# Another order of ScalarE's passes in the steps of a state scan

**Profile.** The page is one execution under the profiler, slowest core; times in us unless marked ns, Lnnn a source line. Parts: engine busy times, 40 slices in busy tenths (PEclk is TensorE's granted clock), DMA queues, the critical chain, the costliest instruction groups (busy, mean ns, idle before and its releaser), DMA issues. The chain is left out here.

```text
span 2426.6 us, 31211 instructions
## 1 busy us (share of the span) xinstructions
PE 2086.6 (86%) x8844; PEld 1227.7 (51%) x8844; DVE 1996.5 (82%) x5164; ACT 1727.6 (71%) x2341; POOL 1445.1 (60%) x1324
## 2 busy tenths in 40 slices
PE   6578988989888888989889898898898895799996
PEld 3234544544444444445445444444454552499982
DVE  7379999998998999999999989999994597733337
ACT  2288888888888888888888888888992542233346
POOL 3566986876877877879868868778776000000001
PEclk9779999999999999999989999999999997799996
DMA  2331221221211211212212212112112100103011
GB/s 70 130 72 38 49 57 25 57 57 25 61 42 38 61 44 38 59 37 50 57 22 60 57 25 60 42 39 51 34 23 54 30 0 2 37 1 81 1 46 34
DMA packets 221584, 107.16 MB, mean 44 GB/s; under 512 B 187733, under 2 KB 217485, under 8 KB 219978
## 3 DMA queue, kind: packets, MB, share of 16 engines
q1 hardware_dynamic: 221138, 104.52, 17.5%
q0 software_dynamic: 112, 0.53, 0.1%
q10 hardware_dynamic: 168, 0.12, 0.0%
HBM read 74.90 MB, written 30.21 MB: 43 GB/s over the span
## 5 line engine op out<-in xcount | busy, mean ns | idle before, releaser
L517 PE MATMUL n_ps_s<-s_u,s_tri 128*128 128x384 f32 (+1 forms) x2240 | 989.7, 530 | 152.8 <-DVE s_u L819 150.6
L819 DVE SCALAR_TENSOR_TENSOR s_u<-s_phi,n_bc,n_ps_s 128x192 f32<-128x192 f32 x2336 | 846.8, 401 | 91.3 <-PE n_ps_s L517 91.3
L809 DVE SCALAR_TENSOR_TENSOR s_u<-s_u,n_bc,n_ps_x 127x192 f32<-127x192 f32 x2336 | 847.5, 401 | 10.7 <-ACT s_u L605 4.8
L711 POOL TENSOR_TENSOR n_half<-s_u 127x384 f32<-127x384 f32 x584 | 581.1, 1001 | 260.4 <-DVE s_u L819 246.9
L588 ACT ACTIVATE s_phi<-n_ps_z 128x512 f32<-128x512 f32 x876 | 508.8, 595 | 153.5 <-PE n_ps_z L480 151.7
L517 PEld LDWEIGHTS n_ps_s<-s_u,s_tri 128*128 128x128 f32 (+1 forms) x2240 | 354.2, 196 | 397.6 <-issue 212.7
L600 ACT ACTIVATE s_u<-s_phi,s_eps 127x1024 f32<-127x1024 f32 x438 | 501.5, 1145 | 0.0
L605 ACT ACTIVATE s_u<-s_u 127x1024 f32<-127x1024 f32 x438 | 447.0, 1057 | 0.0
L480 PE MATMUL n_ps_z<-n_ad,n_z 96*128 96x256 bf16 (+3 forms) x1848 | 355.9, 288 | 35.6 <-ACT s_phi L588 17.8
L480 PEld LDWEIGHTS n_ps_z<-n_ad,n_z 96*128 96x128 bf16 (+3 forms) x1848 | 172.4, 102 | 369.0 <-issue 188.0
L715 POOL TENSOR_TENSOR n_half<-n_half 127x384 f32<-127x384 f32 x292 | 316.3, 1083 | 22.9
(11 more groups left out here) (206 smaller groups left out, 2377.8 us busy)
## 6 DMA issues: line engine op xcount, KB each, us to landing
n_z<-zc_scratch SPq DMA_DIRECT2D x876, 47.6 KB, 2.5
zc_scratch<-n_parts SPq DMA_DIRECT2D x54, 381.0 KB, 3.1
n_xg<-xi_scratch SPq DMA_DIRECT2D x14, 762.0 KB, 4.5
s_tw<-in_tw SPq DMA_DIRECT2D x8, 648.0 KB, 5.0
xi_scratch<-s_phi SPq DMA_DIRECT2D x3, 1152.0 KB, 4.2
xi_scratch<-s_u SPq DMA_DIRECT2D x3, 1152.0 KB, 8.2
p_ti<-in_ti SPq DMA_DIRECT2D x8, 432.0 KB, 3.9
s_low<-in_x SPq DMA_DIRECT2D x2, 864.0 KB, 8.7
```

Of the source, the lines that this page charges most:

```text
L517: nc.tensor.matmul(ps_s[0:ROWS + 1, i % 3, 0:2 * E], tri[0:n, :], xs[0:n, j % B, p * 2 * E:(p + 1) * 2 * E], start=True, stop=True).then_i ...
L711: p_.tensor_tensor(half[:, min(i, 1), :], x[:, 0:2 * E], x[:, 2 * E:4 * E], ALU.add).then_inc(halved, 1)
L809: ins = v_.scalar_tensor_tensor(by_gd(xs[0:ROWS, j % B, n * E:(n + 1) * E]), by_state(gs[0:ROWS, j % 2, :], n), scalar(j, ROWS, 0, n), by_ ...
L819: ins = v_.scalar_tensor_tensor(by_gd(xs[0:ROWS + 1, j % B, n * E:(n + 1) * E]), by_state(phi[0:ROWS + 1, j % PR, :], n), scalar(j, ROWS + ...
```

**Starting point.**

| what | value |
|---|---|
| median of 3 runs | 2430.09 us (2429.61 to 2430.39) |
| the profiled execution, its own time | 2428.44 us |
| its span in the profile | 2426.6 us |
| granted TensorE clock, mean | 0.933 of full speed |
| TensorE matmul busy | 2086.6 us (86%) |
| VectorE busy | 1996.5 us (82%) |
| ScalarE busy | 1727.6 us (71%) |
| GpSimd busy | 1445.1 us (60%) |

**Reference program.**

```python
dA = dlt[..., None] * A_log[None, :, :, None, :]
phi = jnp.exp(-jnp.cumsum(dA, axis=3))
dbx = dlt[..., None] * jnp.swapaxes(b, 2, 3)[:, :, None] * xs[..., None]
h = phi * jnp.cumsum(dbx / (phi + 1e-12), axis=3)
y = jnp.einsum('bkdln,bknl->bkdl', h, c) + Ds[None, :, :, None]
```

**Change tried.** In the step loop of ScalarE the same twelve passes stand in another order. Before, four Exps from PSUM stood together at the start of a step; after, each of the six but the first is followed by a logarithm or an exponential of 1024 columns. The order of every other engine, and every wait, is as before.

```diff
             for s_ in range(FROM, UNTIL):
                 j = s_ + 2
                 if real(j):
-                    for q in range(4):
-                        decay(j, q)
+                    decay(j, 0)
+                    decay(j, 1)
                     guard_log(j, 0)
+                    decay(j, 2)
+                    gain(j, 0)
+                    decay(j, 3)
+                    guard_log(j, 1)
                     decay(j, 4)
-                    guard_log(j, 1)
+                    gain(j, 1)
                     decay(j, 5)
-                    gain(j, 0)
                     guard_log(j, 2)
-                    gain(j, 1)
                     gain(j, 2)
```

**Forecast.** VectorE was taken to bound the state scan, with ScalarE close behind. Two waits of 0.38 us less 0.68 us of handovers, 0.1 us net, 18 times, gave 2430 - 2 = 2428 us, between 2418 and 2436.

**Effect.** New time over old: 0.9981, so close to no change.

| what | before | after |
|---|---|---|
| median | 2428.98 us (14 runs, 2425.67 to 2432.62) | 2425.04 us (14 runs, 2417.13 to 2428.92) |
| the profiled execution, its own time | 2428.44 us | 2419.17 us |
| its span in the profile | 2426.6 us | 2417.3 us |
| granted TensorE clock, mean | 0.933 | 0.934 |
| ScalarE busy | 1727.6 us (71%) | 1763.9 us (73%) |

The ratio of the times is 0.9981, 95% interval 0.9974 to 0.9988: faster by 0.19%, which is 4.6 us (2.9 to 6.3 us). The profiled execution is 9.3 us faster, more than the median. Single executions of one kernel lie up to 12 us apart, so its rows show where time moves, and the ratio shows how much.

The account below looks back on a forecast made before the run.

Parts of the forecast that it names:

- The place and the path: ScalarE, late for TensorE before the softplus in each of 18 groups, holds VectorE 2.53 us; about 2 us gained in all.
- VectorE as the pace: State scan: VectorE's multiply from PSUM holds 846.8 us and waits 91.3 us for TensorE; ScalarE is close behind, not the bound.
- The waits that go: Before each group's softplus, two Exp waits for TensorE's bank refill go, 0.38 us each: 0.27 us idle plus 0.11 us lost overlap.
- The handovers that come: Four times a step a ScalarE pass reads what the pass just before wrote, estimated 0.17 us each, 0.68 us a step.
- The net per softplus: Before each softplus two waits of 0.38 us go and 0.68 us of handovers comes: 0.1 us net gain.
- 18 groups: ScalarE is late for TensorE once in each of 18 groups, at the softplus; 0.1 us net, 18 times, about 2 us.
- The rival that was named: TensorE held at the fourth and fifth bank fill by a late Exp, each group's stall 0.5 us longer: 2439 us; slower had 0.17.

**Why the forecast came out right, and which term was mis-sized.**

The forecast was 2428 us, 2 us less than the 2430 us of the kernel before; measured is a gain of 4.6 us (2.9 to 6.3), 2425.04 against 2428.98 us (the 2430 us is the median of three runs, the 2428.98 us that of 14). The place and the path were right, the size was under half.

The main cause: without the two waits between its Exps, ScalarE begins the next group's softplus 0.19 us earlier in 17 of 146 steps, and VectorE stands behind that softplus. At equal granted clock such a step of VectorE shrank from 19.2 to 19.0 us. With the new order in those 17 steps alone the kernel took 2421.92 us against 2428.98 us (ratio 0.9970, 0.9959 to 0.9981); with it in the other 129 alone 2427.72 us (0.9998, 0.9989 to 1.0007).

**What bounds the scan.** The forecast had VectorE as the pace and ScalarE close behind but off the path in ordinary steps. That held: such steps last 10.40 us from start to start before and after, while the Exps' waits for TensorE fell from 153.5 to 71.8 us.

**The waits that go.** Two waits of an Exp for TensorE's refill of its bank were forecast to go before the softplus, at 0.38 us each. The trace agrees: before, the two Exps start 0.87 us after the pass ahead of them and not 0.49 us, and after the change no such gap is left in that step.

**The handovers that come.** A handover here is a pair of ScalarE passes of which the second reads what the first has just written. Forecast were four new ones at 0.17 us each, from the lost overlap of 0.11 us and an estimate for the rest. They cost less: 0.13 us from an Exp to its logarithm (0.62 against 0.49 us), 0.14 us from a logarithm to its exponential (1.18 against 1.04 us). This is the step of the sum that was mis-sized. The net per softplus is 0.19 us and not 0.1 us. The forecast also spoke of 18 groups; 17 softplus steps lie within the scan's running steps, so this part is 17 x 0.19 = 3.2 us where 2 us was forecast. Three handovers added in those 17 steps, with no wait taken away, moved the softplus 0.43 us later and took the time to 2438.78 us against 2429.49 us (1.0038, 1.0024 to 1.0052); with two of the four removed in all steps it came 0.28 us earlier than with the change, and the time was 2415.80 us against 2428.98 us (0.9946, 0.9933 to 0.9958). So the price of a handover is shown from both sides.

On that overlap the Trainium skill, "ScalarE: Activation LUTs", section "What ACT_TABLE_LOAD costs", says that ScalarE's passes one behind the other overlap by about 93 ns. The trace agrees roughly: a pass of 0.60 us is followed after 0.49 us. What the runs add is that a pass that reads its neighbour's output loses this overlap and a little more, 0.13 to 0.15 us in all.

**What the sum left out.** One part is the clock. The granted clock falls from 2.4 to 1.2 GHz within nearly every softplus step, and a softplus that starts earlier lets TensorE finish two matmuls (1.11 us at the high clock, 2.06 us at the low) ahead of the fall more often. That makes a step 18.1 us and not 19.0 us long. In the two runs with the largest shifts of the softplus (three handovers added, two removed) the time moves by 1.3 and 1.6 times the shift, and in their traces those matmuls ran at the high clock in none and in 10 of 16 groups, against 2 before and 4 with the change. The other part is small: the two steps that follow a change of direction shrank from 10.87 to 10.40 us, 0.9 us in all.

**The rival that was named.** That late Exps would hold TensorE at its bank fills and lengthen each group's stall by 0.5 us, to 2439 us, did not happen. TensorE does wait for the fourth Exp (in the step before the softplus its fill at 1050.03 us stood 0.39 us), but it works two sums ahead of VectorE, and VectorE's ordinary steps kept their 10.40 us. Its stand behind the softplus was 2.53 us before and 2.54 us after in the same group.

**What stays open.** The change in 17 steps alone measured 0.9970 and the whole change 0.9981. The intervals (0.9959 to 0.9981 and 0.9974 to 0.9988) overlap, so whether the new order costs something in the other steps isn't settled. With it in those steps alone no change could be measured, and in the traces they aren't longer with the change. The 7.3 us (4.6 to 10.0) of the change in 17 steps alone is also more than the 3.1 us that its shift of the softplus gives, and more than the 5.1 us that its trace shows in those steps. The clock's share of the gain was read from one profiled execution of each kernel and not isolated by a run, and no run shows what sets the moment of the fall.

**What to carry to other kernels.**

Removing waits from ScalarE paid here only where another engine stood behind its last instruction. Find such steps first (here 17 of 146) and judge the new order there. When passes are reordered to fill a wait, put one unrelated pass between each writer and its reader: with two of the four direct pairs taken apart the gain grew from 4.6 to 13.1 us, with the same passes. A shorter stall ahead of TensorE's matmuls can be worth more than its length where the granted clock falls close by: 0.47 us earlier in 17 steps is 8.0 us, and 13.1 us was measured.

**What the runs showed of the hardware.**

The granted clock of TensorE fell in nearly every group at the same place of the kernel, 0.9 to 5.3 us after the start of the softplus step, and in at most two groups of a trace a second time. Before the fall TensorE had run projections for the softplus (matmuls on 12 of 128 rows, 508 columns). It then stood 0.2 to 1.2 us for ScalarE (before and with the change), but in 5 of the 17 groups before, the clock had fallen ahead of that stand. The low clock lasted 3.4 to 10.2 us in the records, 13.7 us once.

A ScalarE pass that reads what the pass just before it wrote began 0.03 us after that pass's end. One that reads older data began 0.11 us before that end (a pass of 0.60 us was followed after 0.49 us).

The table load for the softplus took 1.28 us, and both what came before and what came after adjoined it closely: the last exponential ends at 1055.35 us, the load begins at 1055.36 us, and the softplus begins at 1056.65 us, 1.29 us later. The Trainium skill, "ScalarE: Activation LUTs", section "What ACT_TABLE_LOAD costs", gives 1283 ns for the load and about 1380 ns more for a drain at a switch of sets. The load's time agrees. The drain isn't in this trace, beyond the 0.11 us of overlap that the exponential ahead of it loses; here the measurement decides.
